# An adaptive-layernorm block on eight cores: a start-up multiply on a tile made on the chip, and two weight loads issued by ScalarE

## The chip, the cores and the metric

The kernel runs on one Trainium2 chip, on 8 cores at once. The cores don't exchange anything: each gets its own copy of the weights and the whole input `x`, rolled so that its own 128 rows come first, and writes 128 of the 1024 output rows. The metric is the device time of one execution in microseconds (us), taken at the slowest of the 8 cores. Lower is better.

## What is computed

All arithmetic is float32; D = 256, 1024 rows, 16 heads of 16, 4 key/value groups, 8 experts of which each row keeps 2.

```python
mod = (silu(c) @ wmod).reshape(1, 6, 1, -1)
sa, ca, ga, sb, cb, gb = (mod[:, i] for i in range(6))
# ga, gb: the sign kept, the size at least 0.25
h = layernorm(x) * (1 + ca) + sa
x = x + ga * attention(h, Wqkv, bqkv, Wout, bout)      # all 1024 rows are keys and values
h = layernorm(x) * (1 + cb) + sb
x = x + gb * experts(h, router, gate_up, down)         # top 2 of 8, softmax over the two
```

So nothing of the attention can start before two things are there: the normalised rows of `x`, and the first third of `mod` (shift `sa` and scale `1 + ca`), for which the product of silu(c) with the weights `wmod_a` is needed.

## The kernel before, in words

Each core does the keys and values of all 1024 rows (8 tiles of 128 rows) and the queries and everything behind them for its own tile. Every engine has its program written out by hand, in order, and waits on semaphores by hand; there is no scheduler. A wait stops all that stands behind it on the same engine. The stages are: loads and layernorm statistics; modulation of the first half (4 tiles); key/value projection; the second half in the same way; then row maxima of the scores, softmax and values; output projection; second layernorm and router; experts.

The start, on which the change acts, is made of these parts.

- SyncE (`_(sp)`, lines 270 to 313) issues every load. Its list is: `first_sb` (101 KB: the vector c, an identity matrix, small tables), `x_pair(0)`, `x_pair(1)` (two tiles of `x`, 256 KB each, line 272), `w_mod_a` (512 KB, line 277), `x_pair(2)`, `x_pair(3)`, `w_qkv` (384 KB, line 280), `rows_all` (biases to all partitions), and then small tables, `w_mod_b` (1 MB), `w_out` and the expert weights.
- ScalarE (line 426) waits for `first_sb` and computes `c_tanh`; VectorE makes from it `c_silu2` (line 628) and two 128x128 tiles `silu_rep` (line 631).
- TensorE (`_(pe)`, from line 860) waits for `first_sb`, does `keep_warm(5, 7)` (line 871: seven products of the identity with itself into a PSUM bank that nobody reads), waits for `silu_rep` and `w_mod_a`, and computes shift and scale as columns (line 865, 8 matmuls of one column each). A float32 matmul is two instructions in the trace (called passes here), so these are 14 and 16 passes; a transpose is one.
- VectorE's list is fixed: statistics and variance of `x_pair(0)`, the same of `x_pair(1)` (lines 592, 597, 599), normalising of one tile of each pair (`normalise_pair(0)`, `normalise_pair(1)`, lines 616 and 603; ScalarE does the other tile, line 434), statistics and variance of `x_pair(2)`, then a wait for `mod_a_full` and the copies of shift and scale (lines 641, 642), statistics of `x_pair(3)`, and then `modulate(0)` (line 623), the modulation of the first four tiles. GpSimd computes the inverse deviations (line 330) in between, and after the last of them clears `qx` (line 337).
- TensorE transposes the four normalised tiles (`transpose_half(0)`, line 895, 8 passes), does `keep_warm(5, 2)` (4 passes of line 871), waits for `w_qkv`, and after the modulation by VectorE (line 623) and ScalarE (line 441) projects keys and values (`project_half(0)`, line 905, 16 passes). The second half (`transpose_half(1)`, queries at line 929, `modulate(1)`, `project_half(1)`) follows in the same way.

Of the kernel before, what the change touches and what calls it, by code (L numbers as in the profile page):

```python
# [15 lines left out]
P = 128  # L16
# [54 lines left out]
GU_AHEAD = 4  # L71

LOW_ON_POOL = 4


FIRST = C + P + EXPERTS + EXPERTS * EXPERTS
# [3 lines left out]
def adaln_block(nc, first, x, wmod_a, wmod_b, wqkv, rows, wout, rwt, bgu, bdown, wgu, wdown, out):  # L80

    with ExitStack() as ctx:
        def sb(name, shape, dt=F32):
            return ctx.enter_context(nc.sbuf_tensor(name, shape, dt))
# [10 lines left out]
        x_sb = sb("x_sb", [P, KT, D])  # L95
        w_mod_b = sb("w_mod_b", [P, C, 4 * D])
        w_qkv = sb("w_qkv", [P, C, QKV])
        rows_all = sb("rows_all", [P, ROWS])
        bout_all = rows_all[:, QKV:QKV + D]
        rb_all = rows_all[:, QKV + D:ROWS]  # L100
# [22 lines left out]
        def w_down(e):  # L123
# [13 lines left out]
        w_mod_a = sb("w_mod_a", [P, C, 2 * D])  # L137
# [64 lines left out]
        ps = ctx.enter_context(nc.psum_tensor("ps", [P, 8, BLK], F32))  # L202


        first_in, mod_a_in, mod_b_in, wqkv_in, rows_in, wout_in, rwt_in, bgu_in, bdown_in, stored = map(
            sem, ("first_in", "mod_a_in", "mod_b_in", "wqkv_in", "rows_in", "wout_in", "rwt_in", "bgu_in",
                  "bdown_in", "stored"))
# [1 line left out]
        gu_in = [sem(f"gu_in{i}") for i in range(EXPERTS // 2)]  # L209
        down_in = [sem(f"down_in{i}") for i in range(2)]  # L210

        q_zero, k_ones, v_ones, half_ready, bgu_zero, pick_ready = map(
            sem, ("q_zero", "k_ones", "v_ones", "half_ready", "bgu_zero", "pick_ready"))

        tanh_c, silu_step, silu_ready, mod_a_full, mod_a_ready, mod_b_full, mod_b_ready = map(
            sem, ("tanh_c", "silu_step", "silu_ready", "mod_a_full", "mod_a_ready", "mod_b_full", "mod_b_ready"))
# [52 lines left out]
        @block.sync  # L269
        def _(sp):  # L270
            def x_pair(tp):
                sp.dma_start(x_sb[:, 2 * tp:2 * tp + 2, :], x[:, 2 * tp:2 * tp + 2, :]).then_inc(x_in[tp], 16)

            sp.dma_start(first_sb[:, :], first).then_inc(first_in, 16)
            x_pair(0)
            x_pair(1)
            sp.dma_start(w_mod_a[:, :, :], wmod_a).then_inc(mod_a_in, 16)
            x_pair(2)
            x_pair(3)
            sp.dma_start(w_qkv[:, :, :], wqkv).then_inc(wqkv_in, 16)  # L280
            sp.dma_start(rows_all[:, :], rows.partition_broadcast(P)).then_inc(rows_in, 16)

            sp.wait_ge(bgu_zero, 1)
            sp.dma_start(b_gu_raw[0:EXPERTS, :], bgu).then_inc(bgu_in, 16)
            sp.dma_start(b_gu_raw[LOW_ROW:LOW_ROW + EXPERTS, :], bgu).then_inc(bgu_in, 16)
            sp.dma_start(rw_t[:, :, :], rwt).then_inc(rwt_in, 16)
            sp.dma_start(b_down[:, :], bdown).then_inc(bdown_in, 16)
            sp.dma_start(w_mod_b[:, :, :], wmod_b).then_inc(mod_b_in, 16)
            sp.dma_start(w_out[:, :, :], wout).then_inc(wout_in, 16)
            for i in range(EXPERTS // 2):  # L290
                if i == 1:

                    sp.wait_ge(xT_full, HALVES)
                if i == 2:

                    sp.wait_ge(q_full, 1)
                    sp.wait_ge(kv_full, HALVES)
                if i == 3:

                    sp.wait_ge(kx_full, SLOTS * HALVES)  # L300
                sp.dma_start(w_gu[i], wgu[:, 2 * i:2 * i + 2, :, :]).then_inc(gu_in[i], 16)
            n = EXPERTS // 2
            for i in range(2):
                if i == 0:

                    sp.wait_ge(gates_full, 2 * C)
                else:

                    sp.wait_ge(gu_lo, 2 * C)
                sp.dma_start(down_raw[i], wdown[:, i * n:(i + 1) * n, :]).then_inc(down_in[i], 16)  # L310

            sp.wait_ge(out_ready, 1)
            sp.dma_start(out, out_sb[:, :]).then_inc(stored, 16)
            sp.wait_ge(stored, 16)

        @block.gpsimd
        def _(pool):
# [84 lines left out]
            def down_low_part(e):  # L402
                pool.wait_ge(down_hi, e + 1)
                nc.gpsimd.tensor_tensor(down_low[:, e % DOWN_BUFS], w_down(e), down_high[:, e % DOWN_BUFS].bitcast(F32),  # L404
                                        ALU.subtract).then_inc(down_lo, 1)
# [7 lines left out]

            for e in range(LOW_ON_POOL):
                if 0 <= e - 3 < EXPERTS - DOWN_BUFS:
# [3 lines left out]
                                        ALU.subtract).then_inc(aT_lo, 1)  # L419
            for e in range(LOW_ON_POOL - 3 + DOWN_BUFS, EXPERTS):  # L420
                down_low_part(e)

        @block.scalar
        def _(act):
            act.wait_ge(first_in, 16)
            nc.scalar.activation(c_tanh[:, :], c_col, ACT.Tanh, scale=0.5).then_inc(tanh_c, 1)

# [135 lines left out]
            def activation_out(e):  # L563
# [7 lines left out]
                nc.scalar.copy(actT_high[:, e % 2], rows).then_inc(aT_ready, 1)  # L571
                if e < LOW_ON_POOL:
                    nc.scalar.copy(actT[:, e % 2], rows).then_inc(aT_copied, 1)  # L573
# [15 lines left out]
        def _(dve):  # L589
# [34 lines left out]
                                        shift_a[:, 1:2], ALU.mult, ALU.add).then_inc(hT_dve, 1)  # L624


            dve.wait_ge(tanh_c, 1)
            nc.vector.scalar_tensor_tensor(c_silu2[:, :], c_tanh[:, :], 1.0, c_col, ALU.add, ALU.mult).then_inc(silu_step, 1)
            dve.wait_ge(silu_step, 1)
# [182 lines left out]
            def limit(e):  # L812

                bank = GU_BANKS[e % len(GU_BANKS)]
                dve.wait_ge(gu_full, e + 1)
                if e >= 2:
                    dve.wait_ge(act_ready, e - 1)
                nc.vector.tensor_scalar(gate_sb[:, e % 2, :], ps[:, bank, 0:INNER], LIMIT, None, ALU.min).then_inc(gate_ready, 1)
                nc.vector.tensor_scalar(up_sb[:, e % 2, :], ps[:, bank, INNER:2 * INNER], 1.0 - LIMIT, 1.0 + LIMIT, ALU.max,
                                        ALU.min).then_inc(up_ready, 1)  # L820
# [14 lines left out]
            def activation_low(e):  # L835
                dve.wait_ge(aT_ready, e + 1)
                nc.vector.tensor_tensor(actT_low[:, e % 2], ps[:, AT_BANKS[e % 2], 0:IC * P].rearrange("p (c t) -> p c t", t=P),
                                        actT_high[:, e % 2].bitcast(F32), ALU.subtract).then_inc(aT_lo_dve, 1)
# [5 lines left out]
            for e in range(EXPERTS):  # L844
                gated(e)
                if e + 2 < EXPERTS:
                    limit(e + 2)
                if e - 1 >= LOW_ON_POOL:
                    activation_low(e - 1)
# [11 lines left out]
        def _(pe):  # L861
# [6 lines left out]
            def keep_warm(bank, times):  # L868

                for _ in range(times):  # L870
                    nc.tensor.matmul(ps[:, bank, 0:P], ident, ident, start=True, stop=True)  # L871

            pe.wait_ge(first_in, 16)
            keep_warm(5, 7)
            pe.wait_ge(silu_ready, C)
            pe.wait_ge(mod_a_in, 16)
            for i in range(2 * C):
# [261 lines left out]
            def activation_rows(e):  # L1139
                pe.wait_ge(act_ready, e + 1)  # L1140

                if 2 <= e < LOW_ON_POOL + 2:
                    pe.wait_ge(aT_copied, e - 1)
                if e >= LOW_ON_POOL + 2:
                    pe.wait_ge(aT_lo_dve, e - 1 - LOW_ON_POOL)
# [92 lines left out]
```

## Time and profile before

| | us |
|---|---|
| median of 3 runs | 107.62 |
| lowest and highest of them | 105.63, 108.21 |
| the profiled execution, its own time | 106.62 |
| its span on the slowest core (core 4) | 104.5 |
| its spans on all cores | 101.4 to 104.5 |
| TensorE, VectorE, ScalarE, GpSimd busy on core 4 | 86.5, 74.4, 51.2, 56.0 |

The span goes from the first to the last instruction of a core; the time of the execution is some 2 us longer. Times of day in the profile count from the start of the span. Engines are PE (TensorE matmuls), PEld (its weight loads), DVE (VectorE), ACT (ScalarE), POOL (GpSimd), SP (SyncE, SPq where it issues DMAs). The busy time of a merged group of matmuls is that of the whole group, from the first start to the last end.

### The profile page before, as it was taken

To read this page: it belongs to the slowest core of one execution; us is meant where nothing else is said; L and a number is where in the kernel's file an instruction comes from. 1 tells how busy PE (TensorE), PEld (TensorE's weight loads), DVE (VectorE), ACT (ScalarE), POOL (GpSimd) and SP (SyncE) were. 2 spreads that over 40 slices of the span, in tenths; PEclk is the share of its full clock that TensorE was granted. 3 is DMA by queue.
4 is the path that set the end of the run, shared out by engine and by line. 5 is a ranking of instruction groups with operands and counts; after the bars stand their busy time and mean duration, and the time that the engine had idled before them with its cause. 6 is when DMAs were issued, how large, how long until landed. Compare 5 with 4: busy or idle time off the path is not lost.

```text
span 104.5 us, 1675 instructions; the slowest of 8 cores (101.4 to 104.5 us)
## 1 busy us (share of the span) xinstructions
PE 86.5 (83%) x539; PEld 65.1 (62%) x539; DVE 74.4 (71%) x175; ACT 51.2 (49%) x112; POOL 56.0 (54%) x57
## 2 busy tenths in 40 slices
PE   0930999999969599996999999849997899996680
PEld 0920998979859485653545464648784567795670
DVE  0425636899898999799994648754799998639631
ACT  4000305273768589895669899601321344445200
POOL 7021314992005739999996595982059222677200
PEclk9997555799999999999999999999999999999759
DMA  2789979939896008970000000000000000000001
GB/s 58 103 84 320 337 188 350 374 97 345 248 342 207 3 3 207 326 254 22 0 0 0 6 0 0 3 0 0 6 0 0 0 0 0 3 0 0 0 0 50
DMA packets 2648, 10.28 MB, mean 98 GB/s; under 512 B 440, under 2 KB 704, under 8 KB 1744
## 3 DMA queue, kind: packets, MB, share of 16 engines
q1 hardware_dynamic: 2640, 10.18, 33.5%
q8 instruction: 4, 0.07, 0.2%
q14 instruction: 4, 0.03, 0.1%
HBM read 10.05 MB, written 0.13 MB: 97 GB/s over the span
## 4 chain that ended last, share of the span: by engine, by line
PE 54%; DVE 24%; DMA 8%; ACT 6%; issue 4%; SPq 1%; DVEq 0%
DMA w_mod_a<-in_wmod_a 8%; DVE neg_half L696 7%; PE ps L1008 7%; PE ps L993 7%; PE ps L905 5%; PE ps L865 4%; PE ps L1157 3%; PE ps L962 3%; DVE probs L825 3%; PE ps L1103 3%; PE ps L1131 3%; DVE probs L832 2%; PE ps L1018 2%; PE ps L1147 2%; PE ps L980 2%
## 5 line engine op out<-in xcount | busy, mean ns | idle before, releaser
L696 DVE TENSOR_REDUCE neg_half<-ps 128x1 f32<-128x512 f32 x32 | 20.4, 684 | 1.3 <-PE ps L962 1.2
L498 ACT ACTIVATE probs<-ps 128x512 f32<-128x512 f32 (+1 forms) x40 | 19.2, 521 | 3.4 <-PE ps L993 3.0
L993 PE MATMUL ps<-queries,keys 128*128 128x512 f32 (+1 forms) x40 | 15.3, 417 | 0.2 <-ACT probs L498 0.2
L962 PE MATMUL ps<-keys,queries 128*128 128x512 f32 x32 | 11.8, 426 | 1.1 <-DVE neg_half L696 1.1
L372 POOL TENSOR_TENSOR queries<-early,gu_high 128x512 fp32r<-128x512 f32 x8 | 10.8, 1377 | 3.3 <-DVE gu_high L720 3.3
L993 PEld LDWEIGHTS ps<-queries,keys 128*128 128x128 f32 x40 | 7.3, 188 | 6.0 <-issue 2.5
L330 POOL TENSOR_TENSOR rstd<-var_eps,minus_half 128x2 f32<-128x2 f32 (+1 forms) x5 | 3.7, 738 | 13.4 <-DVE var_eps L599 13.4
L372 POOL TENSOR_TENSOR gu_low_own<-gu_first,gu_high 128x512 fp32r<-128x512 f32 x4 | 5.1, 1282 | 10.6 <-ACT gu_high L512 10.6
L871 PE MATMUL ps<-first_sb 128*128 128x128 f32 x46 | 8.0, 334 | 2.9 <-DMA first_sb<-in_first 2.9
L1008 PE MATMUL ps<-probs,v_op 128*32 128x256 f32 x128 | 9.6, 389 | 0.0
L871 PEld LDWEIGHTS ps<-first_sb 128*128 128x128 f32 x46 | 7.5, 247 | 2.9 <-DMA first_sb<-in_first 2.9
L404 POOL TENSOR_TENSOR down_parts<-w_mod_b,down_parts 128x512 fp32r<-128x512 f32 x4 | 5.2, 1331 | 5.0 <-DVE score L809 5.0
L571 ACT CAST gu_low_own<-ps 128x256 fp32r<-128x256 f32 x8 | 3.0, 370 | 8.7 <-PE ps L1147 8.7
L962 PEld LDWEIGHTS ps<-keys,queries 128*128 128x128 f32 x32 | 5.8, 188 | 2.2 <-issue 1.8
L865 PE MATMUL ps<-silu_rep,w_mod_a 128*128 128x1 f32 x16 | 3.5, 351 | 4.3 <-DMA w_mod_a<-in_wmod_a 4.3
L1131 PE MATMUL ps<-gu_high,keys 128*128 128x512 f32 x16 | 6.8, 425 | 0.0
L418 POOL TENSOR_TENSOR gu_low_own<-probs,gu_low_own 128x256 fp32r<-128x256 f32 x4 | 3.2, 796 | 6.7 <-ACT probs L573 6.7
L434 ACT ACTIVATE early<-x_sb,minus_mean,rstd 128x256 f32<-128x256 f32 x4 | 2.4, 602 | 8.8 <-DVE minus_mean L616 8.8
L1157 PE MATMUL ps<-down_parts,gu_low_own 128*128 128x256 f32 x32 | 6.3, 328 | 0.0
L865 PEld LDWEIGHTS ps<-silu_rep,w_mod_a 128*128 128x128 f32 x16 | 3.5, 330 | 4.5 <-issue 4.5
L832 DVE SCALAR_TENSOR_TENSOR probs<-probs,half_score 128x256 f32<-128x256 f32 x8 | 6.0, 753 | 0.3
L404 POOL TENSOR_TENSOR down_parts<-gu_first,down_parts 128x512 fp32r<-128x512 f32 x4 | 5.3, 1347 | 1.2 <-ACT down_parts L535 1.2
(144 smaller groups left out, 201.6 us busy)
## 6 DMA issues: line engine op xcount, KB each, us to landing
early<-in_wgu SPq DMA_DIRECT2D x3, 1024.0 KB, 6.4
x_sb<-in_x SPq DMA_DIRECT2D x4, 256.0 KB, 7.8
w_mod_b<-in_wmod_b SPq DMA_DIRECT2D x1, 1024.0 KB, 10.2
gu_first<-in_wgu SPq DMA_DIRECT2D x1, 1024.0 KB, 12.5
w_mod_b<-in_wdown SPq DMA_DIRECT2D x1, 1024.0 KB, 6.6
gu_first<-in_wdown SPq DMA_DIRECT2D x1, 1024.0 KB, 8.4
w_mod_a<-in_wmod_a SPq DMA_DIRECT2D x1, 512.0 KB, 8.2
w_qkv<-in_wqkv SPq DMA_DIRECT2D x1, 384.0 KB, 7.2
```

The lines of the kernel that those rows point to most:

```text
L372: nc.gpsimd.tensor_tensor(gu_low[e][:, c, :], w_gu[e // 2][:, e % 2, c, :], gu_high[:, e, c, :].bitcast(F32), ALU.subtract).then_inc(gu_lo, 1)
L404: nc.gpsimd.tensor_tensor(down_low[:, e % DOWN_BUFS], w_down(e), down_high[:, e % DOWN_BUFS].bitcast(F32), ALU.subtract).then_inc(down_lo, 1)
L498: nc.scalar.activation(probs[:, quad % PROB_BUFS, kt % 4, cols], ps[:, MAX_BANKS + n % SCORE_BANKS, cols], ACT.Exp, scale=1.0 / HD).then_i ...
L696: nc.vector.tensor_reduce(neg_half[:, half, n:n + 1], ps[:, at % MAX_BANKS, :], AXIS_X, ALU.max, negate=True).then_inc(max_done, 1)
L832: nc.vector.scalar_tensor_tensor(act_sb[:, e % 2, :], glu_sb[:, e % 2, :], half_score[:, e:e + 1], up_sb[:, e % 2, :], ALU.mult, ALU.mult) ...
L865: last = nc.tensor.matmul(col, w[:, c, at:at + P], silu_rep[:, c, 0:1], start=(c == 0), stop=(c == C - 1))
L871: nc.tensor.matmul(ps[:, bank, 0:P], ident, ident, start=True, stop=True)
L962: nc.tensor.matmul(ps[:, at % MAX_BANKS, :], q_max[:, g, i, :], k_op[:, g // 2, half * BLK:(half + 1) * BLK], start=True, stop=True).then_ ...
L993: nc.tensor.matmul(ps[:, MAX_BANKS + n % SCORE_BANKS, cols], k_op[:, u // 2, kt * P:(kt + 1) * P], q_exp[:, u, heads, :].rearrange("p i t ...
L1008: last = nc.tensor.matmul(ps[j * VW:(j + 1) * VW, 6, cols], v_op[:, 4 * part + j, u, :], probs[:, quad % PROB_BUFS, j, cols], start=(part ...
L1131: nc.tensor.matmul(ps[:, bank, :], h2_high[:, c, :], gu_high[:, e, c, :], start=False, stop=False)
L1157: nc.tensor.matmul(ps[:, 0, 0:D], actT_high[:, e % 2, c, :], part[:, e % DOWN_BUFS, c, :], start=False, stop=False)
```

## The change

TensorE no longer waits for `first_sb` to begin: VectorE fills a new 128x128 tile `warm` with ones as its first instruction, and TensorE multiplies it by itself 24 times (48 passes) into PSUM bank 5, in place of the 7 products of the identity. The loads of `w_mod_a` and `w_qkv` move from SyncE's list to the head of ScalarE's, ahead of its first wait. All other lists stay as they are.

```diff
+WARM_UP = 24
...
+        warm = sb("warm", [P, P])
...
@@ SyncE @@
             sp.dma_start(first_sb[:, :], first).then_inc(first_in, 16)
             x_pair(0)
             x_pair(1)
-            sp.dma_start(w_mod_a[:, :, :], wmod_a).then_inc(mod_a_in, 16)
             x_pair(2)
             x_pair(3)
-            sp.dma_start(w_qkv[:, :, :], wqkv).then_inc(wqkv_in, 16)
             sp.dma_start(rows_all[:, :], rows.partition_broadcast(P)).then_inc(rows_in, 16)
@@ ScalarE @@
+            act.dma_start(w_mod_a[:, :, :], wmod_a).then_inc(mod_a_in, 16)
+            act.dma_start(w_qkv[:, :, :], wqkv).then_inc(wqkv_in, 16)
             act.wait_ge(first_in, 16)
@@ VectorE @@
+            nc.vector.memset(warm[:, :], 1.0).then_inc(warm_ready, 1)
             dve.wait_ge(tanh_c, 1)
@@ TensorE @@
+            pe.wait_ge(warm_ready, 1)
+            for _ in range(WARM_UP):
+                nc.tensor.matmul(ps[:, 5, 0:P], warm[:, :], warm[:, :], start=True, stop=True)
             pe.wait_ge(first_in, 16)
-            keep_warm(5, 7)
             pe.wait_ge(silu_ready, C)
             pe.wait_ge(mod_a_in, 16)
```

## Rows read from the trace of the kernel before

**Rows 1.** The page's chain that ended last, shares by line, core 4.

```profile
DMA w_mod_a<-in_wmod_a 8%; DVE neg_half L696 7%; PE ps L1008 7%; PE ps L993 7%; PE ps L905 5%; PE ps L865 4%; PE ps L1157 3%; PE ps L962 3%; DVE probs L825 3%; PE ps L1103 3%; PE ps L1131 3%; DVE probs L832 2%; PE ps L1018 2%; PE ps L1147 2%; PE ps L980 2%
```

**Rows 2.** That chain in order of time, core 4: start us, us, what.

```profile
2.08 8.22 DMA w_mod_a<-in_wmod_a
10.44 3.54 PE ps L865 x16
13.98 1.82 PE ps L895 x8
15.91 0.82 DVE early L623
16.86 3.34 PE ps L905 x16
...
22.14 2.05 PE ps L905 x16
...
25.55 0.79 PE ps L865 x8
...
70.50 2.01 PE ps L871 x18
```

**Rows 3.** Timeline, core 4, issues and first work: start us, us, engine, line, operation.

```profile
0.73 0.37 SPq L274 DMA_DIRECT2D first_sb<-in_first  x1
...
2.08 0.43 SPq L277 DMA_DIRECT2D w_mod_a<-in_wmod_a  x1
2.56 2.93 SPq L272 DMA_DIRECT2D x_sb<-in_x  x2
...
2.86 3.29 PE L871 MATMUL ps<-first_sb 128*128 128x128 f32 x14 [2.86 <-DMA first_sb<-in_first]
...
3.27 0.36 DVE L631 TENSOR_SCALAR silu_rep<-c_silu 128x128 f32<-128x128 f32 x2
...
5.53 0.74 SPq L280 DMA_DIRECT2D w_qkv<-in_wqkv  x1
```

**Rows 4.** Timeline, core 4, the layernorm chain of VectorE and GpSimd.

```profile
8.87 0.75 DVE L592 BATCH_NORM_STATS2 stats<-x_sb 128x6 f32<-128x256 f32 x2 [2.99 <-DMA x_sb<-in_x]
...
11.16 0.41 DVE L603 TENSOR_SCALAR early<-x_sb,mean_var,rstd 128x256 f32<-128x256 f32 x1
...
12.54 0.17 DVE L599 TENSOR_SCALAR var_eps<-mean_var 128x2 f32<-128x2 f32 x1
...
14.02 0.16 DVE L641 COPY shift_a<-ps 128x2 f32<-128x2 f32 x1 [1.30 <-PE ps L865]
...
14.16 0.74 DVE L592 BATCH_NORM_STATS2 stats<-x_sb 128x6 f32<-128x256 f32 x2
...
15.91 0.81 DVE L623 TENSOR_SCALAR early<-ps,scale_a,shift_a 128x512 f32<-128x512 f32 x1 [1.00 <-PE ps L895]
...
18.12 1.78 DVE L603 TENSOR_SCALAR early<-x_sb,mean_var,rstd 128x256 f32<-128x256 f32 x1
...
21.18 0.81 DVE L623 TENSOR_SCALAR early<-ps,scale_a,shift_a 128x512 f32<-128x512 f32 x1
```

**Rows 5.** Timeline, core 1: first modulation, first projection, second modulation.

```profile
14.25 0.81 DVE L623 TENSOR_SCALAR early<-ps,scale_a,shift_a 128x512 f32<-128x512 f32 x1 [1.00 <-PE ps L895]
...
15.20 2.05 PE L905 MATMUL ps<-w_qkv,early 128*128 128x128 f32 x16 [0.22 <-DVE early L623]
...
19.07 0.81 DVE L623 TENSOR_SCALAR early<-ps,scale_a,shift_a 128x512 f32<-128x512 f32 x1 [0.17 <-PE ps L895]
```

**Rows 6.** Stretches of core 4: length, busy us per engine, granted PE clock, DMA share, GB/s.

```profile
4.00:5.00 1.00, 1.00 (x7) 1.00 (x6) 0.36 (x2) 0.00 (x0) 0.00 (x0) 1.00 0.52 31
...
6.00:7.00 1.00, 0.15 (x2) 0.00 (x0) 0.00 (x0) 0.00 (x0) 0.71 (x1) 1.00 0.90 68
...
9.00:10.00 1.00, 0.00 (x0) 0.00 (x0) 0.93 (x5) 0.00 (x0) 0.00 (x0) 0.68 0.99 397
10.00:11.00 1.00, 0.56 (x3) 0.59 (x3) 0.49 (x3) 0.60 (x1) 0.81 (x1) 0.50 1.07 414
```

More of the change, by code:

```diff
@@ L210, in adaln_block @@
         down_in = [sem(f"down_in{i}") for i in range(2)]
-        q_zero, k_ones, v_ones, half_ready, bgu_zero, pick_ready = map(
-            sem, ("q_zero", "k_ones", "v_ones", "half_ready", "bgu_zero", "pick_ready"))
+        warm_ready, q_zero, k_ones, v_ones, half_ready, bgu_zero, pick_ready = map(
+            sem, ("warm_ready", "q_zero", "k_ones", "v_ones", "half_ready", "bgu_zero", "pick_ready"))
         tanh_c, silu_step, silu_ready, mod_a_full, mod_a_ready, mod_b_full, mod_b_ready = map(
```

## The prediction

> **What bounds the kernel now.** I read the page's chain by line first [rows 1]: its largest single entry is no engine but the load of `w_mod_a`, 8% of the span, and lines 905 and 865, projection and shift/scale columns, add 5% and 4%. The same chain in order of time [rows 2] shows where they sit: `w_mod_a` is issued at 2.08 us and landed at 10.30; then the 16 column passes take 3.54 us, the transposes 1.82, the first modulation starts at 15.91, and the projection takes 3.34. Behind some 26 us the chain is attention and experts and has no load in it, so a shift of the start is carried to the end almost whole.
>
> The second thing to see is TensorE's speed. A pass of line 871 (128 columns) costs 3.29 / 14 = 0.235 us at the start [rows 3] and 2.01 / 18 = 0.112 us at 70 us [rows 2]. The same projection costs 3.34 us the first time and 2.05 the second; eight column passes at 25.55 take 0.79, that is 0.10 each against 3.54 / 16 = 0.22 [rows 2]. So TensorE runs at its lower level, 1.2 GHz, through nearly all of the start. The granted clock in the stretches says 0.50 at 10 to 11 us; ahead of 9 us it says 1.00, although the 14 passes there lasted as long as slow ones [rows 3, 6]. I trust the durations. The fall to 0.50 came after TensorE had stopped at 6.15 us and stood still.
>
> The third is VectorE. Its statistics of `x_pair(1)` start at 8.87, when that load lands; from there its fixed list runs to the end of the variance of `x_pair(2)` at 12.71 (12.54 + 0.17), then it stands until the shift comes at 14.02, does 0.14 us of copies and 0.74 us of statistics [rows 4]. Without the wait for the shift, the first modulation could start 12.71 - 8.87 + 0.14 + 0.74 = 4.72 us after `x_pair(1)` lands: 13.6 us. That is the second wall, 2.3 us behind the first.
>
> **The warm-up.** VectorE's memset goes first; the nearest row is 0.36 us for two tiles of 128x128 [rows 3], so about 0.2 us, at a time when VectorE would wait for `c_tanh` anyway. It starts about 0.7 us, where the first instructions of the engines stand (the first issue is at 0.73 [rows 3]), so TensorE starts at about 0.95 instead of 2.86. It then has 48 passes. All slow they cost 48 x 0.235 = 11.3 us and end at 12.2; all fast 48 x 0.112 = 5.4 us and end at 6.3. That the clock comes up within the start is seen: the first projection of core 1, at 15.20, is fast (2.05 us [rows 5]), and core 4's record has a fall at 9 us, so it had been up. I take a rise under way and an end about the middle, 9 us. The columns then cost 16 x 0.10 = 1.6 us instead of 3.5, and wait for `w_mod_a` no longer than before. Shift and scale are there by 10.6 us, or by 10.30 + 1.6 = 11.9 if the load is as late as now; with 1.8 us of transposes this path allows the modulation at 13.7 at the latest. It gains at least 2.2 us, and it no longer ends last.
>
> **The two loads.** SyncE's list loses 0.43 and 0.74 us of issues, and its own issue of `x_pair(2)` and `x_pair(3)` (2.93 us now [rows 3]) no longer stands behind `w_mod_a`; rows, small tables, `w_mod_b` and the expert loads are issued earlier, and nothing in the chain waits for them. ScalarE gets 0.43 + 0.74 = 1.2 us ahead of `c_tanh`; with queueing as at SyncE it could be 3 us. `c_tanh` and `silu_rep` then come near 4 to 6 us, under the warm-up, and cost nothing; behind them on ScalarE is only the normalising, after 10 us.
>
> What it does cost is order. Now 101 + 256 + 256 = 613 KB are landed when `x_pair(1)` is. After the change 512 + 384 KB are asked for at the same time from another queue. The stretches at 9 to 11 us move about 400 GB/s with all DMA engines busy, those at 4 to 7 us only 31 to 68 with shares of 0.52 to 0.90 [rows 6]. Lower bound for `x_pair(1)`: 8.87, if the second queue only fills what lies idle (below that only if two queues speed up the slow stretch, for which no row speaks). Upper bound: everything shares by bytes, and `x_pair(1)` lands behind all the 1125 KB that are in at 10.30 today and 384 KB more, 384 / 400 = 0.96 us: 11.26. I take 10.3, a little above the middle, because at 9 us and later the engines are full, and because `x_pair(0)` moves with it and its statistics stand ahead on VectorE.
>
> The Trainium skill (DMA: Bandwidth & Descriptors, Rules for kernel authors) says that spreading loads over the issuing engines doesn't help bandwidth, since all run on the same 16 DMA engines and interleave; only issue time is saved. By that rule it would be the upper bound and the sum below would be near nothing.
>
> **The sum, for core 4.** First modulation: 10.3 + 4.7 = 15.0 instead of 15.91, 0.9 us gained. From there to the second modulation, core 4 takes 21.18 - 15.91 = 5.27 us and core 1, with the fast projection, 19.07 - 14.25 = 4.82 [rows 4, 5]: a warm TensorE is worth only 0.45 here, as VectorE's line 603, 1.78 us long beside GpSimd's memset [rows 4], holds the transposes. But I don't count on a warm one: after the columns (10.6 us) TensorE has only 12 short passes until 16 us. I take 0.2 us as lost to a clock that rises a bit later than now, because the long slow stretch of work ahead of the projection is gone. Net 0.7 us: the profiled execution would take 106.62 - 0.7 = 105.9. Its time lies below the median of the runs, 107.62; the mean of the four times known is 107.0, and from that I forecast 106.3.
>
> The Trainium skill (TensorE: Matmul & The Clock Gate, Loop structure matters more than you think) puts it as a rule that a long wait for a load between matmuls sends TensorE back to the low clock; the fall on core 4 at 9 us agrees [rows 6]. By it the warm-up buys the columns and nothing later.
>
> **Rivals.**
> - *x is not late* (chance 0.25). The second queue fills idle DMA time, `x_pair(1)` stays at 8.87, the modulation starts at 13.6 and the clock stays up: 2.3 + 0.45 = 2.75 us, 104.3. For it: the idle shares at 4 to 6 us. Against: full engines from 9 us, and 896 KB more in flight.
> - *x is as late as can be* (0.17). 11.26 + 4.7 = 15.98: the load of the weights is off the path, that of `x` is on it, nothing is gained: 107.0. For it: the byte sum; against: the low rates early, when the weights would pass.
> - *The clock rises later than before* (0.08), the slower side. The warm-up's credit is spent while TensorE idles from 10.6 to about 12 and again before the projection; today the unbroken slow work from 10.44 brings the clock up within the first projection or behind it. If it comes up only behind the second projection, 16 passes cost 3.34 instead of 2.05 and 8 transposes 1.8 instead of about 0.9: 2.2 us, with `x` fully late 109.2. It decides from a rise later than 22 us on the slowest core. For it: the fall on core 4; against: the passes of the projection are as dense as today and start no later.
> - *The warm-up doesn't warm* (0.03). It ends at 12.2, then 3.5 + 1.8: modulation at 17.6, 1.7 us later, 108.7. Against: every later stage is fast, so dense passes do bring it up.
>
> **How the numbers follow.** My forecast, `x_pair(1)` at 10.3, has 0.47. Its own range is that of the landing from 9.5 to 11, 1.5 us down and up with the spread of the runs: 105.0 to 107.8. To take in most of the first rival and the second, and the spread of 2.6 us that the runs before show, I give 104.2 to 108.4. A measurement of this kernel can tell about 2% from no change, that is 105.0 downwards and 109.2 upwards. Faster by over 2%: all but a little of the first rival and a tail of mine, 0.30. Slower: half of the third rival and of the fourth, 0.06. Within: 0.64.
>
> **What would show it.** Right: passes of the new block at 0.235, then 0.11 us, its end at 8 to 10 us; columns in about 1.6 us; VectorE's wait for the shift gone; statistics of `x_pair(1)` starting near 10.3 and the first modulation 4.7 later; the first projection still above 2.5 us on most cores. Wrong: the modulation follows the transposes or the shift instead of VectorE's statistics; `x_pair(1)` before 9.5 or after 11.3; the projection at 2.05 us everywhere, which would say that the clock outlives the gap.

## The result, and the profile after

| | before | after |
|---|---|---|
| median of 20 runs, us | 106.69 | 106.59 |
| lowest, highest | 105.01, 108.21 | 105.98, 109.0 |
| span of the profiled execution, slowest core | 104.5 (core 4) | 104.5 (core 1) |
| spans of all cores | 101.4 to 104.5 | 100.3 to 104.5 |

The ratio to before is 1.0069, with a 95% interval of 1.0038 to 1.0100: 0.7 us slower, where 0.7 us faster was forecast. In some executions the cores of one die run slower whatever the kernel, and the ratio leaves these slow executions out. Over all 20 runs of each kernel the means are 106.57 and 106.91, 0.3% apart, and the medians of the table nearly equal. So the change gained nothing and more likely cost something, but the size of the loss, 0.3 or 0.7%, depends on which runs are taken.

The chain by line of the slowest core, to be read against [rows 1]:

```profile
DMA x_sb<-in_x 9%; DVE neg_half L699 7%; PE ps L1013 7%; PE ps L998 7%; PE ps L910 6%; DVE probs L828 3%; PE ps L1108 3%; PE ps L967 3%; PE ps L1136 2%; DVE stats L594 2%; PE ps L1162 2%; DVE probs L835 2%; PE ps L1023 2%; PE ps L985 2%; DVE qx L737 2%
```

A load still heads it, but another one: `x` in place of `w_mod_a`. The columns are gone from it, VectorE's statistics (L594) are new, and the projection (L910) has grown from 5% to 6%. The same chain in order of time, against [rows 2]:

```profile
1.15 9.75 DMA x_sb<-in_x
10.92 0.76 DVE stats L594 x2
12.16 0.66 DVE stats L594 x2
13.38 0.87 POOL rstd L330
14.76 0.67 DVE stats L594 x2
16.69 0.72 DVE early L625
17.55 3.75 PE ps L910 x16
21.30 1.38 PE ps L900 x8
22.77 0.82 DVE early L625
```

The timeline of the same core, against [rows 3] and [rows 4]:

```profile
0.72 0.40 ACTq L425 DMA_DIRECT2D w_mod_a<-in_wmod_a  x1
...
1.04 7.54 PE L878 MATMUL ps<-warm 128*128 128x128 f32 x48 [1.04 <-DVE warm L629]
...
1.15 5.35 SPq L274 DMA_DIRECT2D x_sb<-in_x  x4
...
8.42 1.84 PE L868 MATMUL ps<-silu_rep,w_mod_a 128*128 128x1 f32 x16
...
10.92 0.75 DVE L594 BATCH_NORM_STATS2 stats<-x_sb 128x6 f32<-128x256 f32 x2 [4.38 <-DMA x_sb<-in_x]
...
12.07 0.74 DVE L594 BATCH_NORM_STATS2 stats<-x_sb 128x6 f32<-128x256 f32 x2
...
13.74 2.19 PE L900 MATMUL ps<-first_sb,early 128*128 128x128 f32 x8 [3.48 <-DVE early L605]
...
16.61 0.79 DVE L625 TENSOR_SCALAR early<-ps,scale_a,shift_a 128x512 f32<-128x512 f32 x1
...
17.55 3.75 PE L910 MATMUL ps<-w_qkv,early 128*128 128x128 f32 x16 [0.76 <-DVE early L625]
...
18.80 1.78 DVE L605 TENSOR_SCALAR early<-x_sb,mean_var,rstd 128x256 f32<-128x256 f32 x1
...
22.77 0.81 DVE L625 TENSOR_SCALAR early<-ps,scale_a,shift_a 128x512 f32<-128x512 f32 x1 [0.58 <-PE ps L900]
```

The warm-up does its work: the columns take 1.84 us instead of 3.54 and start as soon as the block ends, because `w_mod_a` is already in. But then TensorE stands still for 3.48 us, until `x` has landed and been normalised, and the projection takes 3.75 us, longer than before. Stretches of core 1 (length, busy us of PE, PEld, DVE, ACT, POOL, granted clock, DMA share, GB/s) say why:

```profile
6.00:9.00 3.00, 3.00 (x30) 3.00 (x29) 0.50 (x3) 0.00 (x0) 0.00 (x0) 1.00 0.88 131
...
10.00:11.00 1.00, 0.27 (x3) 0.18 (x2) 0.08 (x1) 0.00 (x0) 0.00 (x0) 1.00 1.04 400
11.00:12.00 1.00, 0.00 (x0) 0.00 (x0) 0.93 (x5) 0.00 (x0) 0.00 (x0) 0.96 1.07 411
12.00:14.00 2.00, 0.26 (x1) 0.26 (x2) 1.62 (x8) 0.51 (x1) 1.32 (x2) 0.50 1.08 306
...
18.00:20.00 2.00, 2.00 (x11) 2.00 (x11) 1.42 (x3) 1.14 (x2) 2.00 (x2) 0.50 0.83 344
20.00:22.00 2.00, 2.00 (x12) 2.00 (x11) 1.15 (x3) 0.10 (x1) 2.00 (x3) 0.50 0.07 29
22.00:24.00 2.00, 1.80 (x11) 1.37 (x10) 1.42 (x4) 1.29 (x2) 1.85 (x4) 0.96 0.00 0
```

The granted clock falls from 2.4 to 1.2 GHz at 12 us, while TensorE idles, and is back only at 22. And the loads crawl at 131 GB/s from 6 to 9 us. Its DMA issues (KB, us to landing):

```profile
x_sb<-in_x SPq DMA_DIRECT2D x4, 256.0 KB, 10.0
...
w_mod_a<-in_wmod_a ACTq DMA_DIRECT2D x1, 512.0 KB, 6.1
```

One core is not the kernel. The same marks on all eight cores, each a mean of eight starting times read from the timelines (in brackets the latest core), for this and for the experiments below:

| kernel | x_pair(0) statistics | x_pair(1) statistics | columns | first modulation | second modulation | first row maximum | ratio | medians, this and before beside it |
|---|---|---|---|---|---|---|---|---|
| before | 6.3 | 8.6 | 10.0 | 15.5 (16.2) | 20.4 | 26.2 (27.0) | 1 | 106.69 |
| after | 9.3 | 10.6 | 8.8 | 15.1 (16.6) | 20.9 | 26.4 (28.2) | 1.007 | 106.59, 106.69 |
| loads_only | 9.4 | 11.0 | 8.3 | 15.5 (16.1) | 21.1 | 26.8 (27.7) | 1.005 | 106.84, 106.59 |
| qkv_back | 8.8 | 10.4 | 8.7 | 15.0 (16.2) | 20.9 | 26.4 (27.6) | 0.995 | 105.95, 106.59 |
| mod_a_back | 8.4 | 10.3 | 11.5 | 16.4 (17.5) | 21.2 | 27.1 (28.2) | 1.012 | 107.10, 106.98 |
| after_fill | 9.2 | 10.9 | 8.5 | 15.5 (16.3) | 20.3 | 26.2 (27.0) | 0.996 | 106.19, 106.59 |
| after_fill_zero_early | 9.2 | 10.7 | 8.9 | 15.3 (16.1) | 19.3 | 24.8 (25.6) | 0.974 | 104.78, 106.98 |
| warm_only | 6.3 | 8.0 | 9.7 | 13.6 (15.7) | 18.6 | 24.4 (26.5) | 0.992 | 105.68, 106.59 |
| warm_only_fill | 6.8 | 9.4 | 10.6 | 15.7 (17.7) | 20.6 | 26.4 (28.5) | 1.014 | 107.31, 106.20 |
| warm_only_zero_early | 6.6 | 9.2 | 10.5 | 14.6 (16.1) | 19.2 | 24.7 (25.9) | 0.989 | 104.55, 106.20 |
| fill_zero_early | 6.4 | 8.6 | 10.0 | 15.3 (17.3) | 20.2 | 25.7 (28.3) | 1.006 | 106.40, 106.20 |
| warm34 | 6.4 | 9.0 | 11.0 | 14.0 (14.5) | 18.8 | 24.7 (25.2) | 0.989 | 105.59, 106.98 |
| warm34_zero_early | 6.3 | 8.8 | 11.0 | 14.1 (14.6) | 18.0 | 23.6 (24.0) | 0.968 | 103.71, 106.98 |
| weights_wait_x | 5.6 | 7.0 | 17.0 | 22.5 (24.8) | 27.3 | 33.2 (35.5) | 1.076 | 114.00, 106.20 |

The marks are of single executions. Among the seven kernels that load in the old order (before, fill_zero_early, the three warm_only and the two warm34) the mean of `x_pair(1)` goes from 8.0 to 9.4, and that of the columns, where they wait for `w_mod_a`, from 9.7 to 10.6, so a difference of half a microsecond in one mark means little. The shift of `x` stands clear of that: 10.3 to 11.0 in all six kernels with a moved load at the head of ScalarE's list. On seven of the changed kernel's cores the statistics of `x_pair(1)` start 1.15 us behind those of `x_pair(0)`, as soon as VectorE is through with these. There the landing of `x_pair(0)` sets both, and its statistics start 3.0 us later than before as a mean.

From before to after: `x_pair(1)` 2.0 us later, the first modulation still 0.3 us earlier, the second 0.4 us later, since the way between the two has grown from 5.0 to 5.7 us. The first row maximum is 0.2 us later as a mean, 1.3 us on the latest core.

Yet the slowest core has a span of 104.5 us in both. From the first row maximum to the end a core takes 76.3 to 76.5 us in either kernel, but core 4 of before takes 77.6, and cores 3 and 7 of the changed kernel 77.7 and 77.5. On these the granted clock falls to 1.2 GHz once more near 98 us. Core 4 of before, core 3 and core 1 after, from 98 to 100 us:

```profile
98.00:100.00 2.00, 1.77 (x8) 1.77 (x9) 0.94 (x3) 0.38 (x1) 0.00 (x0) 0.53 0.00 0
...
98.00:100.00 2.00, 2.00 (x10) 2.00 (x11) 0.68 (x2) 0.37 (x1) 0.00 (x0) 0.51 0.00 0
...
98.00:100.00 2.00, 1.21 (x10) 1.00 (x10) 1.74 (x3) 0.40 (x2) 0.64 (x1) 1.00 0.03 8
```

This late fall costs a core some 1.2 us and strikes other cores in each version, so one profiled span can't show what a change of the start is worth. Over the fourteen kernels profiled here and below, 19 of 58 cores with a fast first projection (2.05 us or less) end 0.8 to 1.5 us late with such a fall, and 4 of 48 others; six cores of the two warm34 kernels, whose granted clock stood at 0.81 from 80 us on, are not counted. So a part of what a warm start gains may be given back at the end. Why is not shown.

### The profile page after: what moved, and what is told of

The parts are those of the page before. It is cut to its first block, busy times and chain, and to the rows that moved or that the text cites. A ratio compares the mean times of both kernels' runs of the same rounds, so it can differ in the third digit from the quotient of the medians.

```text
span 104.5 us, 1744 instructions; the slowest of 8 cores (100.3 to 104.5 us)
## 1 busy us (share of the span) xinstructions
PE 88.5 (85%) x573; PEld 67.0 (64%) x573; DVE 73.8 (71%) x176; ACT 51.3 (49%) x112; POOL 56.0 (54%) x57
## 3 DMA queue, kind: packets, MB, share of 16 engines
q1 hardware_dynamic: 2352, 9.27, 26.8%
## 4 chain that ended last, share of the span: by engine, by line
PE 49%; DVE 29%; DMA 9%; ACT 5%; issue 4%; POOL 1%; SPq 0%; DVEq 0%
DMA x_sb<-in_x 9%; DVE neg_half L699 7%; PE ps L1013 7%; PE ps L998 7%; PE ps L910 6%; DVE probs L828 3%; PE ps L1108 3%; PE ps L967 3%; PE ps L1136 2%; DVE stats L594 2%; PE ps L1162 2%; DVE probs L835 2%; PE ps L1023 2%; PE ps L985 2%; DVE qx L737 2%
## 5 line engine op out<-in xcount | busy, mean ns | idle before, releaser
L699 DVE TENSOR_REDUCE neg_half<-ps 128x1 f32<-128x512 f32 x32 | 20.4, 683 | 1.2 <-PE ps L967 1.1
L500 ACT ACTIVATE probs<-ps 128x512 f32<-128x512 f32 (+1 forms) x40 | 19.2, 522 | 3.5 <-PE ps L998 3.1
L967 PE MATMUL ps<-keys,queries 128*128 128x512 f32 x32 | 11.8, 426 | 1.0 <-DVE neg_half L699 1.0
L330 POOL TENSOR_TENSOR rstd<-var_eps,minus_half 128x2 f32<-128x2 f32 (+1 forms) x5 | 3.7, 736 | 14.1 <-DVE var_eps L601 14.1
L878 PE MATMUL ps<-warm 128*128 128x128 f32 x48 | 7.5, 334 | 1.0 <-DVE warm L629 1.0
L878 PEld LDWEIGHTS ps<-warm 128*128 128x128 f32 x48 | 7.4, 247 | 1.0 <-DVE warm L629 1.0
L900 PE MATMUL ps<-first_sb,early 128*128 128x128 f32 x16 | 3.8, 398 | 3.5 <-DVE early L605 3.5
L910 PE MATMUL ps<-w_qkv,early 128*128 128x128 f32 x32 | 5.8, 354 | 1.0 <-DVE early L625 1.0
L910 PEld LDWEIGHTS ps<-w_qkv,early 128*128 128x128 f32 x32 | 5.3, 261 | 1.6 <-issue 1.0
L594 DVE BATCH_NORM_STATS2 stats<-x_sb 128x6 f32<-128x256 f32 x8 | 3.0, 416 | 4.4 <-DMA x_sb<-in_x 4.4
## 6 DMA issues: line engine op xcount, KB each, us to landing
gu_first<-in_wgu SPq DMA_DIRECT2D x1, 1024.0 KB, 10.5
w_qkv<-in_wqkv ACTq DMA_DIRECT2D x1, 384.0 KB, 10.4
```

What stands on the lines that cost most here:

```text
L500: nc.scalar.activation(probs[:, quad % PROB_BUFS, kt % 4, cols], ps[:, MAX_BANKS + n % SCORE_BANKS, cols], ACT.Exp, scale=1.0 / HD).then_i ...
L594: nc.vector.bn_stats(stats[:, t, :], of[i]).then_inc(stat_step, 1)
L699: nc.vector.tensor_reduce(neg_half[:, half, n:n + 1], ps[:, at % MAX_BANKS, :], AXIS_X, ALU.max, negate=True).then_inc(max_done, 1)
L878: nc.tensor.matmul(ps[:, 5, 0:P], warm[:, :], warm[:, :], start=True, stop=True)
L910: last = nc.tensor.matmul(ps[:, 4 + half, at:at + 2 * KV], hT[:, c, t * P:(t + 1) * P], w_qkv[:, c, D:QKV], start=(c == 0), stop=(c == C - 1))
L967: nc.tensor.matmul(ps[:, at % MAX_BANKS, :], q_max[:, g, i, :], k_op[:, g // 2, half * BLK:(half + 1) * BLK], start=True, stop=True).then_ ...
```

## The experiments

Two theories stood at the start. X: the weights asked for from a second queue hold `x` back. C: the clock raised by the warm-up is lost before the projection and comes back late. Each ratio is to the kernel before, timed beside it on the same chip. The four experiments of the first group (loads_only, warm_only, after_fill, qkv_back) have 10 to 12 runs each; the changed kernel was timed apart from all of them. The ratios of warm_only_fill and of the last group (mod_a_back, after_fill_zero_early and the two with 34 products) rest on two or three runs, so their medians over all runs in the table above are to be read beside them.

**loads_only: the moved loads, without the warm-up.**

```diff
@@ kernel before @@
-            sp.dma_start(w_mod_a[:, :, :], wmod_a).then_inc(mod_a_in, 16)
-            sp.dma_start(w_qkv[:, :, :], wqkv).then_inc(wqkv_in, 16)
+            act.dma_start(w_mod_a[:, :, :], wmod_a).then_inc(mod_a_in, 16)
+            act.dma_start(w_qkv[:, :, :], wqkv).then_inc(wqkv_in, 16)
```

> Only the two loads move to ScalarE; TensorE keeps its 7 products of the identity. Theory X (the weights asked for from a second queue hold x back): the statistics of x_pair(1) start near 10.6 us as a mean over the cores, as in the changed kernel, w_mod_a is in long before, the first modulation starts near 15.3; with the slow projection behind it the time is that of the changed kernel or 0.3 us more, ratio to before 1.005 to 1.012. Theory C (what was lost is only the clock, lost by the warm-up): x doesn't matter, TensorE is slow up to the projection as before and comes up as before, ratio 0.995 to 1.000.

Measured: 1.0047 (1.0014 to 1.0079). Timeline of its core 4:

```profile
7.45 3.41 PE L865 MATMUL ps<-silu_rep,w_mod_a 128*128 128x1 f32 x16
...
10.06 0.75 DVE L592 BATCH_NORM_STATS2 stats<-x_sb 128x6 f32<-128x256 f32 x2 [4.99 <-DMA x_sb<-in_x]
...
11.21 0.74 DVE L592 BATCH_NORM_STATS2 stats<-x_sb 128x6 f32<-128x256 f32 x2
...
15.74 0.80 DVE L623 TENSOR_SCALAR early<-ps,scale_a,shift_a 128x512 f32<-128x512 f32 x1
```

In the kernel before this core had `x_pair(1)` at 8.87, columns at 10.44 and the first modulation at 15.91 [rows 2, 4]. Now the columns start 3 us earlier and the modulation only 0.2, as it hangs on `x`. Theory X holds at its first test, and the moved loads alone make the kernel slower, if by little (the medians over all runs are 0.2% apart).

What theory C left out shows here too. On five of eight cores the first projection took 3.75 us, as in the changed kernel, though there is no warm-up whose clock could be lost. Core 1:

```profile
16.96 3.75 PE L905 MATMUL ps<-w_qkv,early 128*128 128x128 f32 x16 [0.77 <-DVE early L623]
```

The second modulation comes 5.6 us behind the first instead of 5.0. So the moved loads lengthen this way, with the warm-up or without it, and by the table it goes with `w_mod_a`: 5.9 us where that load alone is moved (qkv_back), 4.8 where `w_qkv` alone is (mod_a_back). The columns then run early, apart from the projection, and that is the likely reason. It is not settled, as TensorE of core 1 here has no idle stretch of even 1 us between 5.87 and 16.96 and is still slow.

**warm_only: the warm-up, with all loads in SyncE's old order.**

```diff
@@ changed kernel @@
             x_pair(1)
+            sp.dma_start(w_mod_a[:, :, :], wmod_a).then_inc(mod_a_in, 16)
             x_pair(2)
             x_pair(3)
+            sp.dma_start(w_qkv[:, :, :], wqkv).then_inc(wqkv_in, 16)
...
-            act.dma_start(w_mod_a[:, :, :], wmod_a).then_inc(mod_a_in, 16)
-            act.dma_start(w_qkv[:, :, :], wqkv).then_inc(wqkv_in, 16)
```

> Only the warm-up; all loads in SyncE's old order. Theory X: x_pair(1) at 8.9 us as before, w_mod_a near 10, columns in 1.84 us, first modulation near 13.7 (x plus 4.7) instead of 15.5; if the first projection is fast the gain is 1.8 us or more, ratio 0.983; if it is slow 1.0 us, ratio 0.990. Theory C alone: the projection is slow and the clock comes up late as in the changed kernel, ratio 1.000 to 1.007.

Measured: 0.9920 (0.9886 to 0.9954). `x` is back at its old times, the first modulation 1.8 us earlier as a mean, and the second again 5.0 us behind the first. A part of the 1.8 is this execution's early landings (8.0 against 8.6), and the cores differ. On four cores the clock stayed up and the projection took 2.02 us; on the others the gap between the end of the block and `w_mod_a` let it fall. Core 4 is of the second kind:

```profile
1.04 7.47 PE L878 MATMUL ps<-warm 128*128 128x128 f32 x48 [1.04 <-DVE warm L629]
...
10.40 2.31 PE L868 MATMUL ps<-silu_rep,w_mod_a 128*128 128x1 f32 x16 [1.90 <-DMA w_mod_a<-in_wmod_a]
...
15.60 3.45 PE L910 MATMUL ps<-w_qkv,early 128*128 128x128 f32 x16 [0.22 <-DVE early L625]
```

So both halves of the change have a sign of their own: the warm-up gains 0.8%, the loads lose 0.5%, and together they lose 0.7%, each with an interval of some 0.3% up and down. They don't add up. With `x` late the warm-up has little to give: from loads_only to the changed kernel the first modulation comes 0.4 us earlier, from before to warm_only 1.8.

**after_fill: the changed kernel, with TensorE kept busy.**

```diff
             last.then_inc(mod_a_full, 1)
+            keep_warm(5, 10)
...
             transpose_half(0)
-            keep_warm(5, 2)
+            keep_warm(5, 8)
```

> The changed kernel with TensorE kept busy: 10 more products of the identity behind the columns and 8 instead of 2 behind the first transposes. Theory C: the first projection takes 2.05 us on all cores instead of 3.75, the second modulation comes 4.8 us behind the first instead of 5.7, 0.9 us less: ratio to before 0.998 against 1.007 of the changed kernel. Theory X alone: the path is held by x and VectorE, ratio stays 1.005 to 1.009.

Measured: 0.9959 (0.9918 to 0.9999). All eight first projections took 2.02 us, the second modulation came 4.8 us behind the first, and `x` stayed late. Theory C holds beside X: the lost clock cost 0.6 us at the second modulation (20.3 against 20.9) and about 1% by the ratios of two kernels that were not timed side by side.

**qkv_back and mod_a_back: only one of the two loads is moved.**

```diff
@@ qkv_back, against the changed kernel @@
             x_pair(3)
+            sp.dma_start(w_qkv[:, :, :], wqkv).then_inc(wqkv_in, 16)
...
-            act.dma_start(w_qkv[:, :, :], wqkv).then_inc(wqkv_in, 16)
@@ mod_a_back, against the changed kernel @@
             x_pair(1)
+            sp.dma_start(w_mod_a[:, :, :], wmod_a).then_inc(mod_a_in, 16)
...
-            act.dma_start(w_mod_a[:, :, :], wmod_a).then_inc(mod_a_in, 16)
```

> The changed kernel, but w_qkv is issued by SyncE again in its old place; only w_mod_a comes from ScalarE. Theory X: 384 KB fewer are in flight beside x, x_pair(1) starts its statistics about 1 us earlier, 9.6 as a mean, and the time falls by 0.5 to 0.9 us: ratio 0.998 to 1.002. Theory C alone: no change against the changed kernel, 1.007.

> The changed kernel, but w_mod_a is issued by SyncE again in its old place; only w_qkv comes from ScalarE. Theory X: 384 KB instead of 896 are asked for ahead of x, so x_pair(1) starts its statistics between 8.6 and 10.4, near 9.6, and w_mod_a lands near 11; the warm-up's gap ahead of the columns is as in warm_only or longer: ratio 0.994 to 1.002. If bytes don't matter and the second queue does, x is as late as in the changed kernel, 10.6.

Measured: qkv_back 0.9945 (0.9910 to 0.9980), mod_a_back 1.0121 (1.0053 to 1.0188). Neither came as expected. Either load alone holds `x_pair(1)` at 10.3 to 10.4, nearly as late as both together, so the delay doesn't go in proportion to the bytes asked for. (The statistics of `x_pair(0)`, which stand ahead, do follow them in order: 8.4, 8.8 and 9.3 us with 384, 512 and 896 KB.) mod_a_back is the worst start of the two: `x` and `w_mod_a` are both late, and on five of its cores the columns, behind a gap of up to 3.7 us, took 3.4 to 3.5 us. How much time that costs is not settled: its ratio rests on three runs, and the medians over all its runs and those of before differ by 0.1%. qkv_back is 1.2% faster than the changed kernel by two ratios taken apart, while the means of its marks are the same up to the first row maximum. Its latest core has that mark 0.6 us earlier (27.6 against 28.2), and none of its cores has the late fall of the clock that two cores of the changed kernel have. Both are of one execution each, so where the 1.2% comes from is open.

**weights_wait_x: ScalarE issues the weights when x has landed.**

```diff
@@ changed kernel @@
-            act.dma_start(w_mod_a[:, :, :], wmod_a).then_inc(mod_a_in, 16)
-            act.dma_start(w_qkv[:, :, :], wqkv).then_inc(wqkv_in, 16)
             act.wait_ge(first_in, 16)
             nc.scalar.activation(c_tanh[:, :], c_col, ACT.Tanh, scale=0.5).then_inc(tanh_c, 1)
+            act.wait_ge(x_in[0], 16)
+            act.wait_ge(x_in[1], 16)
+            act.dma_start(w_mod_a[:, :, :], wmod_a).then_inc(mod_a_in, 16)
+            act.dma_start(w_qkv[:, :, :], wqkv).then_inc(wqkv_in, 16)
```

> The changed kernel, but ScalarE issues the two weights only when x_pair(0) and x_pair(1) have landed. Theory X (the weights in flight hold x back): the statistics of x_pair(0) and x_pair(1) start as before, 6.3 and 8.3 us as means, instead of 9.3 and 10.6. w_mod_a then lands late, 11 to 13 us, beside x_pair(2) and w_mod_b, and the first modulation waits for it: 15 to 16 us, ratio 1.00 to 1.01. If it is the second queue's mere existence or SyncE's own faster issues that hold x back, x stays at 9.3 and 10.6.

Measured: 1.0755 (1.0699 to 1.0812). `x` came at 5.6 and 7.0 us as means, earlier than in any other version: it is the weights in flight that hold it back, and not the way SyncE issues it. What was not expected is the price on the other side (only 1.00 to 1.01 was). From the DMA issues of its core 1:

```profile
w_mod_a<-in_wmod_a ACTq DMA_DIRECT2D x1, 512.0 KB, 11.8
```

Issued at 7.45 us, `w_mod_a` landed at 19.3; over the cores the columns began at 13.0 to 19.3. By then SyncE had issued `w_mod_b` (1 MB) and was issuing the expert weights; that `w_mod_a` shared with all of them is the likely reason, but no run took them away.

**warm_only_fill, warm_only_zero_early and fill_zero_early: two repairs on warm_only.** The fill is as above, with `keep_warm(5, 4)` behind the columns. The other edit moves GpSimd's clearing of `qx` off VectorE's last normalising:

```diff
+            nc.gpsimd.memset(qx[:, :, :, :].bitcast(F32), 0.0).then_inc(q_zero, 1)
             pool.wait_ge(half_ready, 1)
             for tp in range(PAIRS):
                 inverse_deviation(tp, slice(2 * tp, 2 * tp + 2))
-                if tp == PAIRS - 1:
-                    nc.gpsimd.memset(qx[:, :, :, :].bitcast(F32), 0.0).then_inc(q_zero, 1)
```

> The warm-up alone (loads in SyncE's old order), with 4 more products behind the columns and 8 instead of 2 behind the first transposes. If the clock is the rest of the loss there, every first projection takes 2.05 us and the second modulation comes 4.8 us behind the first on all cores; warm_only has this on 4 of 8 cores and spends 0.2 us more as a mean but 0.5 on the slowest: ratio to before 0.986 to 0.989 against 0.992. If fill work delays the transposes instead, 0.992 or above.

> The warm-up alone, and GpSimd clears qx ahead of its first wait instead of beside VectorE's last normalising. If VectorE's list is the second wall behind the first modulation, line 603 (1.78 us) falls to 0.41 and the second modulation comes up to 1.3 us earlier where the projection is fast (4.8 becomes some 3.6 us), less where it is slow: ratio 0.980 to 0.988. If TensorE holds that stretch, no change against warm_only, 0.992.

> Both edits together on the warm-up alone: projection fast everywhere and no VectorE stall. The two should add: ratio 0.974 to 0.982.

Measured: 1.0139 (1.0075 to 1.0203), 0.9892 (0.9828 to 0.9957), 1.0058 (1.0011 to 1.0105). The fill had been expected to gain (0.986 to 0.989) and both edits together still more (0.974 to 0.982). Good in the changed kernel, it is bad here. The timeline of TensorE on core 0 of warm_only_fill shows why:

```profile
1.04 7.58 PE L878 MATMUL ps<-warm 128*128 128x128 f32 x48 [1.04 <-DVE warm L629]
11.12 2.74 PE L868 MATMUL ps<-silu_rep,w_mod_a 128*128 128x1 f32 x16 [2.50 <-DMA w_mod_a<-in_wmod_a]
13.71 2.06 PE L874 MATMUL ps<-first_sb 128*128 128x128 f32 x8
15.56 1.91 PE L901 MATMUL ps<-first_sb,early 128*128 128x128 f32 x8
17.27 2.70 PE L874 MATMUL ps<-first_sb 128*128 128x128 f32 x16
19.81 1.95 PE L911 MATMUL ps<-w_qkv,early 128*128 128x128 f32 x16
```

The idle stretch comes ahead of the columns here, and the granted clock is 0.50 from 12 to 18 us, so the clock is down when the fill starts; its first eight passes take 2.06 us, where eighteen took 2.01 at the high clock [rows 2], and they stand in front of work that is ready. A part of the loss of this one execution is its late `w_mod_a` (columns at 10.6 against 9.7 as means). To take that out, here are two cores whose columns start at the same time, core 1 of warm_only and core 0 of warm_only_fill:

```profile
11.10 2.63 PE L868 MATMUL ps<-silu_rep,w_mod_a 128*128 128x1 f32 x16 [2.43 <-DMA w_mod_a<-in_wmod_a]
15.65 0.81 DVE L625 TENSOR_SCALAR early<-ps,scale_a,shift_a 128x512 f32<-128x512 f32 x1 [1.00 <-PE ps L900]
...
11.12 2.74 PE L868 MATMUL ps<-silu_rep,w_mod_a 128*128 128x1 f32 x16 [2.50 <-DMA w_mod_a<-in_wmod_a]
17.59 0.81 DVE L625 TENSOR_SCALAR early<-ps,scale_a,shift_a 128x512 f32<-128x512 f32 x1 [2.82 <-PE ps L901]
```

With the fill the modulation starts 1.9 us later. Fill that comes behind the gap only adds to the path.

**warm34 and warm34_zero_early: bridge the gap from its front.** Against warm_only, and warm_only_zero_early, the one edit is this (after_fill_zero_early is after_fill with the memset moved):

```diff
-WARM_UP = 24
+WARM_UP = 34
```

> The warm-up alone, loads in SyncE's order, with 34 products instead of 24, so that it ends near 10.5 us, where w_mod_a lands, instead of 8.7. If warm_only_fill lost because its clock was already down when the fill came, the clock now stays up on the cores where w_mod_a lands by 11 us: columns 1.9 us everywhere, first projection near 2.05 on most cores, no fill behind them: ratio 0.984 to 0.992. If fill work costs by itself, it is slower than warm_only: above 0.995.

> The same with qx cleared early. VectorE's 1.4 us come off where the projection is fast: ratio 0.976 to 0.986, the best of all versions.

> The changed kernel, kept busy behind the columns and the first transposes (after_fill, 0.996), with qx cleared early. x stays late (statistics of x_pair(1) near 10.8), the second modulation comes 4.0 instead of 4.8 us behind the first: ratio 0.986 to 0.990. If it is under warm34_zero_early, the early weights are worth having after all.

Measured: warm34 0.9891 (0.9818 to 0.9965), warm34_zero_early 0.9681 (0.9569 to 0.9792), after_fill_zero_early 0.9743 (0.9639 to 0.9846). With 34 products all projections took 2.02 us and the latest core of warm34 modulated at 14.5 instead of 15.7. Core 4 of warm34_zero_early:

```profile
1.04 10.79 PE L877 MATMUL ps<-warm 128*128 128x128 f32 x68 [1.04 <-DVE warm L628]
...
2.75 1.81 POOL L335 MEMSET qx<- 128x2048 f32 x1
...
11.67 1.84 PE L867 MATMUL ps<-silu_rep,w_mod_a 128*128 128x1 f32 x16
...
14.56 0.81 DVE L624 TENSOR_SCALAR early<-ps,scale_a,shift_a 128x512 f32<-128x512 f32 x1
...
15.52 2.02 PE L909 MATMUL ps<-w_qkv,early 128*128 128x128 f32 x16 [0.63 <-DVE early L624]
...
16.97 0.40 DVE L604 TENSOR_SCALAR early<-x_sb,mean_var,rstd 128x256 f32<-128x256 f32 x1
```

The normalising that took 1.78 us beside the memset [rows 4] takes 0.40. This version had a median of 103.71 us, where before had 106.98 beside it, and is the fastest of all. It did better than expected (0.976 to 0.986), and so did after_fill_zero_early (0.986 to 0.990). What the early memset is worth is less sure than that it pays. On warm34 and after_fill the second modulation comes 4.0 us behind the first with it, instead of 4.8, and the first row maximum 1.1 and 1.4 us earlier. The ratio is better by 0.3% (on warm_only), 0.8% (on warm_only_fill), 2.1% (on warm34) and 2.2% (on after_fill), with intervals of 0.3 to 1.1% on each side of either ratio, and the first and the last of these pairs were not timed on the same chip.

## Why the prediction failed

- *The sum* had the wrong sign. The mechanisms it named were there, but two of its terms were mis-sized: the gain at the first modulation (0.9 us taken, 0.3 measured) and the loss to the clock (0.2 taken, 0.7 measured). Neither alone would have turned the sign: 0.9 - 0.7 leaves 0.2 us gained, and 0.3 - 0.2 leaves 0.1. Measured, the second modulation is 0.4 us later.
- *The gain at the first modulation, 0.9 us.* Measured 0.3 as a mean. I had taken it from core 4 (15.91), one of the latest before; the mean was 15.5. The distance "4.72 us behind the statistics" was near (16.61 - 12.07 = 4.54 on core 1). The metric is the slowest core, and on the latest core the first modulation came later, at 16.6 instead of 16.2 us.
- *The landing of x, "I take 10.3".* The mean start of these statistics is 10.6, close to it, but it runs from 8.7 to 12.1, and core 1 is beyond what I called the upper bound, 11.26. That bound was a byte sum at 400 GB/s; the loads ran at 131 GB/s from 6 to 9 us there. It also gave too little to the statistics of `x_pair(0)`, which stand ahead: they start on `x`'s arrival at 10.92 and hold those of `x_pair(1)` to 12.07.
- *The clock, "0.2 us as lost".* I had compared core 1 and core 4 of before, a warm and a half-warm projection, and called the difference of 0.45 us all that the clock was worth there. After the change six of eight cores are slow through the whole first projection (3.6 to 3.75 us), and three of them through most of the second transposes too, which I had priced only in a rival with a chance of 0.08. The way between the modulations grew by 0.7 us, to 6.2 on core 1; keeping TensorE busy (after_fill) took it back to 4.8. The cause I gave, that the long slow work ahead of the projection is gone, fits the two halves taken alone (loads_only has the longer way too, 5.6, and warm_only has not, 5.0), but no run shows it by itself.
- *The warm-up itself* was priced right: start at 1.04 us (forecast 0.95), columns behind it from 8.4 to 9.4 (9), in 1.84 us (1.6), and shift and scale no longer the last to arrive. That its end fell near 9 is luck in part, as it was only a middle between 6.3 and 12.2.
- *The time itself*, a median of 106.59 beside the forecast 106.3, is luck too: the 107.0 that I started from was 0.3 above the median of 20 runs of before.
- The Trainium skill (DMA: Bandwidth & Descriptors, Rules for kernel authors) says that spreading loads over the issuing engines doesn't help bandwidth; loads_only agrees, at 1.0047. The Trainium skill (TensorE: Matmul & The Clock Gate, Loop structure matters more than you think) says that a long wait for a load sends TensorE back to the low clock; the fall at 12 us on core 1, within the idle 3.48 us, agrees. I cited both and gave them too little in the sum.
- *The earlier landing of the weights bought little:* `w_mod_a` did land at 6.8 us on core 1, but TensorE was in its own warm-up until 8.4, and the modulation hung on `x`.

## What to carry to other kernels

A load that is moved ahead of others is paid by those others; ask which of the two is needed last by the longer list, and read that on every core, as the slowest one counts. A warm-up is worth only as much as the work directly behind it: let it run until the real work can start, since an idle gap gives the clock back and filler behind the gap runs at half speed in front of work that is ready. When a chain moves to another engine, look at once for what slows that engine: here GpSimd's memset, as long as it lay beside VectorE's normalising.

## What was not expected of the hardware

The first loads are slow on many cores in either order: core 1 got 131 GB/s from 6 to 9 us after the change, core 4 68 GB/s at 6 us before it [rows 6], and both some 400 from 10 to 12 us. The cores differ: cores 3 and 6 of before moved 387 and 408 GB/s from 7 to 8 us already, in the same execution as core 4. A second queue of 384 KB delays the first queue's `x` about as much as one of 896 KB (10.3 against 10.6 us). A 512 KB load issued at 7.45 us, with megabytes issued ahead of it on the other queue, took 11.8 us to land, where the same load issued first took 6.1. What makes the early loads slow wasn't found.
